# Splitting the expert weights on ScalarE and VectorE in an unrolled expert stage, and another order in the tail of the text steps

## The chip, the core and the metric

The kernel runs on one core of a Trainium2 chip. The core has five engines that work side by side and meet only at semaphores: TensorE (PE, matmuls; PEld is its weight load), VectorE (DVE), ScalarE (ACT), GpSimd (POOL) and SyncE (SP, which here issues nearly all DMA transfers). SP executes its transfers' issues in program order, so a wait on SP holds back every issue behind it. The metric is the device time of one execution in microseconds (us). The profile shows one execution; its span runs from the first to the last instruction.

## The reference, cut to what matters

Four parts follow one another: an attention-free transformer over image tokens, a text encoder of four layers, an additive-attention layer over both, and a mixture of eight experts. The change touches the text encoder and the experts. Every matrix product is in float32.

```python
# text encoder: 8 sequences of 128 tokens, d = 256, 16 heads, 4 layers
def _block(h, p):
    Q, K, V = (heads(wq), heads(wk), heads(wv))
    attn = jax.nn.softmax(jnp.einsum('bhqk,bhlk->bhql', Q, K) / np.sqrt(KD), axis=-1)
    out = jnp.einsum('bhql,bhlv->bhqv', attn, V).transpose(0, 2, 1, 3).reshape(B, n, d) @ wc
    h = _layernorm(h + out, gg1, e1)
    ff = jax.nn.relu(h @ w1 + bb1) @ w2 + bb2
    return _layernorm(h + ff, gg2, e2)
...
# experts: N = 3072 tokens, 8 experts, 2 per token, capacity 960 rows per expert
exp_batches = jnp.einsum('nec,nd->ecd', sec_mask, xf)
h = jax.nn.gelu(jnp.einsum('ecd,edh->ech', exp_batches, c_fc), approximate=False)
exp_out = jnp.einsum('ech,ehd->ecd', h, c_proj)
out = jnp.einsum('nec,ecd->nd', cb, exp_out)
```

## The kernel before

**The stages.** Each phase is a block with one instruction stream per engine, written by hand; nothing is scheduled by a tool. What runs when follows from the order in each stream and from the semaphore waits.

**The text stage** has eight steps (two halves of the batch, `G = 4` sequences each, times four layers), unrolled. Step t's attention is interleaved with the feed-forward part of step t-1. In the last quarter of a step, its tail, the first work of step t+1 is put between the last pieces of step t: `h_columns(t+1, j)` transposes the rows of sequence j on TensorE into PSUM bank 6, `h_out` on ScalarE copies them to `hT`, `v_rows(t+1, j)` multiplies them with Wv into bank 7, `v_out` copies that out, and `qk_columns(t+1, dc)` makes K and Q for all four sequences (`k_out` on VectorE, `q_out` on ScalarE). Since `h_columns` has one bank and `v_rows` another, each `h_columns` waits for the copy of the one ahead of it, and each `v_rows` for the copies of its own columns and of the `v_rows` before. `out_project(t, 3)` and `h1_columns(t, 3)` finish step t, and `scores(t+1, 0)` opens the next one; it waits for `q_done` and `k_done`.

**The expert stage** has 16 steps, two half batches of 480 rows for each of eight experts. Step n is: `columns(n)` (TensorE transposes the rows of x, 8 matmuls), `up(n)` (48 matmuls of 480 columns), the gelu on ScalarE, `down(n)` (four output tiles of 24 matmuls each). A float32 product is made of three products of float32r parts, so every operand is split into a high part (a rounded copy) and a low part (the rest): x on VectorE (`columns_out`), the gelu on ScalarE and VectorE (`split_gelu`), the weights on GpSimd (`split`). TensorE's order is `up(n+1)`, `columns(n+2)`, `down(n)`; VectorE's is `split_gelu(n+1)`, `columns_out(n+2)`, `rows_out(n)`. `rows_out(n)` copies the four tiles of `down(n)` out of two banks, so the third tile of `down(n)` waits for the first copy (`ye_done`). All engines run these steps in loops of four steps, with the last four behind the loop.

**The transfers.** `w_raw` (WS) holds the raw weights of one expert, two transfers of 1 MB. SP's step n first issues, where n is even, both weight transfers of expert n/2 (they wait for `w_hi`, that the raw weights ahead are split), then the rows of step n (480 KB), and last the store of the result of step n-2, which waits for `ye_done`. So the rows of step n stand behind the store of step n-3. Expert 0's weights are loaded and split in the router stage already (`first_w`).

**The end.** When all results are stored, GpSimd gathers two rows per token, 48 indirect transfers, VectorE adds them, SP stores the output.

## Time and profile before

| what | value |
|---|---|
| runs | 1610.41, 1611.79, 1615.99 us, median 1611.79 |
| the profiled execution | 1615.94 us, span 1613.7 us, 2.2 us outside the span |
| TensorE busy | 1271.1 us, 79% of the span, mean granted clock 0.880 |
| VectorE, ScalarE, GpSimd busy | 828.3, 463.4, 281.8 us |
| text steps | from the first `h_columns` at 140.52 us; the tails of steps 0 to 6 begin at 212.92, 285.98, 359.04, 433.75, 508.51, 583.27 and 656.33 us |
| expert stage | first transfer issued at 1126.48 us, last matmul over at about 1543.65 us |
| gathers and output | from there to the end of the span |

The profiled execution is 4.15 us above the median of the runs. A time that the prediction takes off is taken off both.

### The profile page before, as it was taken

The page shows a single profiled execution, that of the slowest core. Times are in us where ns is not written, and L with a number is a line of the kernel's source. Part 1 is how long each engine was busy: PE and PEld are TensorE (multiplying, and loading weights), DVE is VectorE, ACT ScalarE, POOL GpSimd, SP SyncE. Part 2 cuts the span into 40 slices and gives each one's busy share as a digit, 9 for nine tenths or more (in the row PEclk, how much of TensorE's full clock was granted, in tenths as well). Part 3 has the DMA queues.
Part 4 walks back from the last instruction along what each step waited for, and adds up shares of the span by engine and source line. Part 5 has one row for each costly group of instructions (what it writes and reads, how often), then busy time and mean ns, then how long its engine had stood idle before and what let it go on. Part 6 is the DMA issues. An engine that isn't in the chain of part 4 may idle for free. (4 is left out here: it accounts for less than half of the span.)

```text
span 1613.7 us, 19810 instructions
## 1 busy us (share of the span) xinstructions
PE 1271.1 (79%) x7115; PEld 917.7 (57%) x7115; DVE 828.3 (51%) x1797; ACT 463.4 (29%) x1009; POOL 281.8 (17%) x253
## 2 busy tenths in 40 slices
PE   5885789999999999997688885800798989989920
PEld 3653456564646566564454553700698888988920
DVE  2785446574646465553477776320535444454323
ACT  1111233433343433332022221300433334243300
POOL 2000001010101010010100001065303331233046
PEclk9896689999999999998799998555799999999965
DMA  3062000003002100000000001422212323123034
GB/s 85 20 196 49 1 1 1 1 1 95 1 1 84 12 1 1 1 1 0 1 1 0 0 1 65 183 72 96 77 53 74 101 76 101 37 88 93 22 111 148
DMA packets 58440, 78.75 MB, mean 49 GB/s; under 512 B 10752, under 2 KB 50816, under 8 KB 57856
## 3 DMA queue, kind: packets, MB, share of 16 engines
q1 hardware_dynamic: 51792, 63.83, 13.4%
q0 software_dynamic: 4992, 13.64, 2.8%
q8 instruction: 44, 0.72, 0.2%
q10 hardware_dynamic: 1584, 0.33, 0.1%
q14 instruction: 28, 0.23, 0.0%
HBM read 52.62 MB, written 25.17 MB: 48 GB/s over the span
## 5 line engine op out<-in xcount | busy, mean ns | idle before, releaser
L1612 DVE TENSOR_TENSOR gelu_lo<-gelu_raw,gelu_hi 128x480 fp32r<-128x480 f32 x128 | 123.1, 969 | 105.1 <-ACT gelu_hi L1587 105.1
L1559 PE MATMUL banks<-w_proj_hi,gelu_hi 128*120 128x256 f32 x512 | 148.8, 291 | 0.0
L1559 PE MATMUL banks<-w_proj_hi,gelu_lo 128*120 128x256 f32 x512 | 147.4, 288 | 0.0
L1559 PE MATMUL banks<-w_proj_lo,gelu_hi 128*120 128x256 f32 x512 | 146.9, 287 | 0.0
L857 DVE TENSOR_REDUCE neg_max<-banks 128x8 f32<-128x1024 f32 x64 | 78.2, 1223 | 127.8 <-PE banks L564 127.8
L622 PE MATMUL banks<-h1T,w 128*128 128x512 f32 x256 | 130.2, 641 | 0.5 <-ACT h1T L766 0.5
L1585 ACT ACTIVATE gelu_raw<-banks 128x480 f32<-128x480 f32 x128 | 73.0, 570 | 190.5 <-PE banks L1548 178.6
L633 PE MATMUL banks<-w,ff1T 128*128 128x256 f32 x512 | 121.4, 384 | 0.8 <-ACT ff1T L772 0.8
L1548 PE MATMUL banks<-x_expertT_hi,w_fc_hi 128*128 128x480 f32 x256 | 99.5, 389 | 8.7 <-DVE x_expertT_lo L1606 6.8
L633 PEld LDWEIGHTS banks<-w,ff1T 128*128 128x128 f32 x512 | 94.5, 190 | 17.8 <-issue 4.6
L1538 PE MATMUL banks<-consts,x_expert 120*128 120x120 f32 x128 | 19.4, 304 | 105.4 <-DMA x_expert<-dispatched 105.4
L1548 PE MATMUL banks<-x_expertT_hi,w_fc_lo 128*128 128x480 f32 x256 | 99.6, 389 | 0.0
L1548 PE MATMUL banks<-x_expertT_lo,w_fc_hi 128*128 128x480 f32 x256 | 99.1, 387 | 0.0
L1559 PEld LDWEIGHTS banks<-w_proj_lo,gelu_hi 128*120 128x120 f32 x512 | 97.5, 190 | 0.0
L1559 PEld LDWEIGHTS banks<-w_proj_hi,gelu_hi 128*120 128x120 f32 x512 | 97.4, 190 | 0.0
L1559 PEld LDWEIGHTS banks<-w_proj_hi,gelu_lo 128*120 128x120 f32 x512 | 97.0, 190 | 0.0
L762 ACT ACTIVATE probsT<-banks 128x512 f32<-128x512 f32 x128 | 69.5, 595 | 88.2 <-PE banks L582 88.2
L578 PE MATMUL banks<-qT_masked,kT 32*128 32x256 f32 x512 | 84.7, 421 | 9.7 <-ACT shiftT L754 9.7
L1596 DVE COPY y_rows<-banks 120x256 f32<-120x256 f32 x64 | 27.1, 423 | 120.4 <-PE banks L1559 120.4
L1051 PE MATMUL banks<-a_w,a_gT 128*128 128x512 f32 x192 | 88.0, 604 | 0.0
L496 POOL TENSOR_TENSOR txt_rs<-txt_ve,consts 128x1 f32<-128x1 f32 x32 | 17.6, 549 | 376.1 <-DVE txt_ve L876 376.1
L564 PE MATMUL banks<-kT_masked,qT 32*128 32x256 f32 x512 | 77.8, 424 | 1.8 <-ACT qT_masked L747 1.8
(216 smaller groups left out, 2440.3 us busy)
## 6 DMA issues: line engine op xcount, KB each, us to landing
w<-in_L_txt_W SPq DMA_DIRECT2D x8, 1024.0 KB, 8.5
w_raw<-in_L_ffn_c_fc SPq DMA_DIRECT2D x8, 1024.0 KB, 7.9
w_raw<-in_L_ffn_c_proj SPq DMA_DIRECT2D x8, 1024.0 KB, 11.1
dispatched<-zeros SPq DMA_DIRECT2D x4, 1920.0 KB, 12.6
x_expert<-dispatched SPq DMA_DIRECT2D x16, 480.0 KB, 6.7
expert_out<-y_rows SPq DMA_DIRECT2D x16, 480.0 KB, 3.9
out<-hidden SPq DMA_DIRECT2D x24, 128.0 KB, 1.9
tok_x<-in_x SPq DMA_DIRECT2D x8, 256.0 KB, 3.5
```

What stands on the lines that cost most here:

```text
L564: last = nc.tensor.matmul(ps[:, BA + x, c * 256:(c + 1) * 256], QT[r:r + 32, c, j * P:(j + 1) * P], K2[r:r + 32, c, j, :, :].rearrange("p ...
L578: nc.tensor.matmul(ps[:, BB + x, c * 256:(c + 1) * 256], KT[r:r + 32, c, j * P:(j + 1) * P], Q2[r:r + 32, c, j, :, :].rearrange("p e l -> ...
L622: last = nc.tensor.matmul(ps[:, BD[m % 2], :], w_of(t)["w1"][:, c, m * P:(m + 1) * P], h1T[:, c, :], start=(c == 0), stop=(c == DC - 1))
L633: last = nc.tensor.matmul(ps[:, BD[j % 2], 0:D], F1T[:, m, j * P:(j + 1) * P], w_of(t)["w2"][:, m, :], start=(m == 0), stop=(m == MC - 1))
L762: nc.scalar.activation(PR[:, n % 2, x, :], ps[:, BB + x, :], ACT.Exp).then_inc(g["exp_done"], 1)
L857: ch.link(nc.vector.tensor_reduce(out=NM[:], in_=ps[:, BA:BA + 2, :].rearrange("p b (i l) -> p (b i) l", i=4), op=ALU.max, axis=AX.X, nega ...
L1051: last = nc.tensor.matmul(ps[:, (6 if j == 1 else 0) + i, :], GT[:, j, c, :], W[:, c, 2 * i:2 * i + 2, :].rearrange("p i n -> p (i n)"), s ...
L1548: last = nc.tensor.matmul(ps[:, FCB[m % 4], 0:HALF], FC[slot][x][:, c, m * P:(m + 1) * P], XT[y][:, h, c, :], start=((c, x, y) == (0, 0, 0 ...
L1559: last = nc.tensor.matmul(ps[0:CT, 5 + t % 2, 0:D], GH[x][:, h, m, t * CT:(t + 1) * CT], PJ[slot][y][:, m, :], start=((m, x, y) == (0, 0, ...
L1585: nc.scalar.activation(G4[:, m % 4, :], ps[:, FCB[m % 4], 0:HALF], ACT.Gelu).then_inc(g["gelu_done"], 1)
L1596: nc.vector.tensor_copy(YO[:, h, t, :], ps[0:CT, 5 + t % 2, 0:D]).then_inc(g["ye_done"], 1)
L1612: nc.vector.tensor_tensor(out=GH[1][:, h, m, :], in0=G4[:, m % 4, :], in1=GH[0][:, h, m, :].bitcast(F32), op=ALU.subtract).then_inc(g["g_s ...
```

## The change

Two parts that have nothing to do with each other.

In the expert stage the loops are gone: every engine's 16 steps are written out. GpSimd splits no weights. The weights of the next expert are cut into four pieces of 128x512 for each of the two matrices; after every second gelu of an odd step n ScalarE makes the high part of one piece of `c_fc` of expert (n+1)/2 (`weight_hi`) and VectorE its low part (`weight_lo`); in an even step n it is `c_proj` of expert n/2. There are new semaphores, `fc_hi`, `fc_lo`, `pj_hi`, `pj_lo`. SP issues the rows of step n as soon as step n-2 has transposed its own, the two weight transfers apart and each behind rows, and the store of step n-4 last.

In the text stage `h_columns` uses bank 7, and `v_rows` uses banks 6 and 1 in turn, so that it waits only for the copy two before. In the tail a transposition now stands ahead of the `v_rows` that it used to follow, `v_rows(t+1, 2)` and `(t+1, 3)` stand together, `out_project(t, 3)` comes ahead of `qk_columns(t+1, 0)`, and VectorE does `residual1(t, 3)` ahead of `k_out(t+1, 0)` and `norm1(t, 3)` ahead of `k_out(t+1, 1)`. `qk_columns` waits at its start for all `v_done` and `ht_done`.

```diff
-                pe.wait_ge(g["v_done"], START + G * t + j)
+                pe.wait_ge(g["v_done"], START + G * t + j - 1)
...
             def qk_columns(t, dc):
+                pe.wait_ge(g["v_done"], START + G * t + G)
+                pe.wait_ge(g["ht_done"], START + G * t + G)
                 for i, bank in ((1, BA + dc), (0, BD[dc])):
-                    if i == 0 and dc == 1:
-                        pe.wait_ge(g["v_done"], START + G * t + G)
...
                 if more:
+                    h_columns(t + 1, 1)
                     v_rows(t + 1, 0)
-                    for j in (1, 2):
-                        h_columns(t + 1, j)
-                        v_rows(t + 1, j)
+                    h_columns(t + 1, 2)
+                    v_rows(t + 1, 1)
                 values(t, 7)
                 h1_columns(t, 2)
                 if more:
                     h_columns(t + 1, 3)
+                    v_rows(t + 1, 2)
                     v_rows(t + 1, 3)
+                out_project(t, 3)
+                if more:
                     qk_columns(t + 1, 0)
-                out_project(t, 3)
-                if more:
                     qk_columns(t + 1, 1)
                 h1_columns(t, 3)
...
+            def rows_in(n):
+                if n >= 2:
+                    sp.wait_ge(g["xe_tr"], START + 2 * n - 2)
+                sp.dma_start(XE[:, n % 2, :, :], xd[n]).then_inc(g[f"xe_loaded{n % 2}"], 16)
+
+            def weights_raw(x, which):
+                if x > 1:
+                    sp.wait_ge(g[("fc_lo", "pj_lo")[which]], START + PIECES * (x - 1))
...
+            for n in range(STEPS):
+                rows_in(n)
+                if n % 2 == 1 and 1 <= (n - 1) // 2 < E:
+                    weights_raw((n - 1) // 2, 0)
+                if n % 2 == 0 and 1 <= (n - 2) // 2 < E:
+                    weights_raw((n - 2) // 2, 1)
+                if n >= 4:
+                    store(n - 4)
...
-                    nc.gpsimd.tensor_copy(hi, WS[:, x, :]).then_inc(g["w_hi"], 1)
...
-                    nc.gpsimd.tensor_tensor(out=lo, in0=WS[:, x, :], in1=hi.bitcast(F32), op=ALU.subtract).then_inc(g["w_hi"], 1)
...
+            def weight_hi(n, i):
+                made = piece(n, i)
+                if made is None:
+                    return
+                x, which, raw, hi, lo = made
+                if i == 0:
+                    act.wait_ge(g[f"ew_loaded{which}"], START + 16 * x + 16)
...
+                nc.scalar.activation(hi, raw, ACT.Copy).then_inc(g[("fc_hi", "pj_hi")[which]], 1)
...
+                    if m % 2 == 1:
+                        weight_hi(n, m // 2)
...
+                dve.wait_ge(g[("fc_hi", "pj_hi")[which]], START + PIECES * (x - 1) + i + 1)
+                nc.vector.tensor_tensor(out=lo, in0=raw, in1=hi.bitcast(F32), op=ALU.subtract).then_inc(g[("fc_lo", "pj_lo")[which]], 1)
```

SP's stream in the expert stage, before: one pass of the loop's first two steps (`ISA` rows set registers; `expert_out` is the store of a result).

```order
L187 ISA [waits w_hi]
L187 DMA w_raw<-in_L_ffn_c_fc 128x2x1024
L188 DMA w_raw<-in_L_ffn_c_proj 128x8x256
L1479 ISA
L1480 ISA [waits xe_tr]
L1480 DMA x_expert<-dispatched 120x4x256
L1485 ISA
L1486 ISA [waits ye_done]
L1486 DMA expert_out<-y_rows 120x4x256
```

The same stream after, from the rows of step 4 on.

```order
L1484 DMA x_expert<-dispatched 120x4x256 [waits xe_tr]
L1492 DMA w_raw<-in_L_ffn_c_proj 128x8x256
L1496 DMA expert_out<-y_rows 120x4x256 [waits ye_done]
L1484 DMA x_expert<-dispatched 120x4x256 [waits xe_tr]
L1490 DMA w_raw<-in_L_ffn_c_fc 128x2x1024 [waits fc_lo]
L1496 DMA expert_out<-y_rows 120x4x256 [waits ye_done]
L1484 DMA x_expert<-dispatched 120x4x256 [waits xe_tr]
L1492 DMA w_raw<-in_L_ffn_c_proj 128x8x256 [waits pj_lo]
```

The rows of x moved from behind both weight transfers to ahead of one, and the store from between two steps' rows to four steps back.

VectorE's stream in one expert step before (`gelu_lo` is `split_gelu`, `x_expertT` is `columns_out`, `y_rows` is `rows_out`).

```order
L1612 TENSOR_TENSOR gelu_lo<-gelu_raw,gelu_hi 128x480 [waits g_hi,down_mm]
L1612 TENSOR_TENSOR gelu_lo<-gelu_raw,gelu_hi 128x480 [waits g_hi] x7
L1603 CAST x_expertT_hi<-banks 128x480 [waits xe_tr,fc_mm]
L1603 CAST x_expertT_hi<-banks 128x480 [waits xe_tr]
L1606 TENSOR_TENSOR x_expertT_lo<-banks,x_expertT_hi 128x480 [waits xt_hi] x2
L1596 COPY y_rows<-banks 120x256 [waits down_mm,y_stored0]
```

The same after, from the fifth gelu of an odd step on.

```order
L1634 TENSOR_TENSOR gelu_lo<-gelu_raw,gelu_hi 128x480 [waits g_hi] x2
L1628 TENSOR_TENSOR w_fc_lo<-w_raw,w_fc_hi 128x512 [waits fc_hi]
L1634 TENSOR_TENSOR gelu_lo<-gelu_raw,gelu_hi 128x480 [waits g_hi] x2
L1628 TENSOR_TENSOR w_fc_lo<-w_raw,w_fc_hi 128x512 [waits fc_hi]
L1617 CAST x_expertT_hi<-banks 128x480 [waits xe_tr,fc_mm]
L1617 CAST x_expertT_hi<-banks 128x480 [waits xe_tr]
L1620 TENSOR_TENSOR x_expertT_lo<-banks,x_expertT_hi 128x480 [waits xt_hi] x2
L1610 COPY y_rows<-banks 120x256 [waits down_mm,y_stored0]
```

Four instructions on the weights came in among the eight of `split_gelu`, and the last of them stands ahead of `columns_out` and `rows_out`.

TensorE's stream in the tail of a text step, before (`hidden` rows are `h_columns`, `w_qkv,hT` rows with 256 columns are `v_rows`, L597 `values(t, 7)`, L611 `h1_columns`, L553 `qk_columns`, L605 `out_project`, L564 `scores`).

```order
L545 MATMUL banks<-w_qkv,hT 128x256 x2
L536 MATMUL banks<-consts,hidden 128x128 x2
L545 MATMUL banks<-w_qkv,hT 128x256 x2
L597 MATMUL banks<-probsT,v_ones 32x4x32 x8
L611 MATMUL banks<-consts,z 128x128 x2
L536 MATMUL banks<-consts,hidden 128x128 x2
L545 MATMUL banks<-w_qkv,hT 128x256 x2
L553 MATMUL banks<-hT,w_qkv 128x512 x4
L605 MATMUL banks<-w_c,heads_outT 128x256 x2
L553 MATMUL banks<-hT,w_qkv 128x512 x4
L611 MATMUL banks<-consts,z 128x128 x2
L564 MATMUL banks<-kT_masked,qT 128x256 x4
```

The same tail after.

```order
L537 MATMUL banks<-consts,hidden 128x128 x2
L546 MATMUL banks<-w_qkv,hT 128x256 x2
L598 MATMUL banks<-probsT,v_ones 32x4x32 x8
L612 MATMUL banks<-consts,z 128x128 x2
L537 MATMUL banks<-consts,hidden 128x128 x2
L546 MATMUL banks<-w_qkv,hT 128x256 x4
L606 MATMUL banks<-w_c,heads_outT 128x256 x2
L554 MATMUL banks<-hT,w_qkv 128x512 x8
L612 MATMUL banks<-consts,z 128x128 x2
L565 MATMUL banks<-kT_masked,qT 128x256 x4
```

Ahead of `v_rows(t+1, 3)` there now stands other work than the transposition that it needs, and `out_project(t, 3)` moved ahead of both halves of `qk_columns`.

## Rows read from the trace of the kernel before

**Rows 1.** The page's chain that ended last: shares by line.
```profile
PE banks L1559 12%; PE banks L1548 6%; DMA x_expert<-dispatched 4%; POOL w_raw L1526 2%; DMA w_raw<-expert_out,gather_at 1%; PE banks L1538 1%; DVE gelu_lo L1612 1%; SPq L188 1%; DMA expert_out<-y_rows 0%; DVE hidden L1627 0%; DVE hidden L1629 0%; DVE y_rows L1596 0%; SPq L187 0%; SPq L1486 0%; ACT L1585 0%
```

**Rows 2.** That chain in time order: start us, length us, what.
```profile
1156.19 13.15 PE banks L1548 x48
...
1203.96 0.44 DVE y_rows L1596
...
1207.42 10.90 DMA x_expert<-dispatched
...
1218.46 1.03 PE banks L1538 x8
1219.50 12.77 PE banks L1559 x96
...
1463.55 10.79 DMA x_expert<-dispatched
...
1488.20 10.46 PE banks L1548 x48
1498.65 0.82 PE banks L1538 x8
1499.48 11.25 PE banks L1559 x96
...
1521.19 22.46 PE banks L1559 x192
```

**Rows 3.** Stretches: length, PE, PEld, DVE, ACT, POOL busy; PEclk; DMA share; GB/s.
```profile
1204.00:1219.00 15.00, 10.92 (x53) 9.16 (x52) 8.98 (x9) 9.42 (x16) 5.87 (x2) 1.00 0.71 205
1219.00:1232.00 13.00, 13.00 (x101) 13.00 (x100) 5.40 (x8) 0.00 (x0) 7.94 (x3) 0.87 0.01 2
...
1488.00:1511.00 23.00, 23.00 (x157) 21.45 (x155) 9.37 (x17) 9.43 (x16) 0.00 (x0) 1.00 0.16 43
```

**Rows 4.** Timeline, first expert steps: start us, us, engine, line; [idle before <-releaser].
```profile
1140.66 12.33 DVE L1612 TENSOR_TENSOR gelu_lo<-gelu_raw,gelu_hi 128x480 fp32r<-128x480 f32 x7 [5.54 <-ACT gelu_hi L1587]
...
1145.31 4.89 POOL L1511 TENSOR_TENSOR w_proj_lo<-w_raw,w_proj_hi 128x2048 fp32r<-128x2048 f32 x1
...
1148.43 0.98 PE L1538 MATMUL banks<-consts,x_expert 120*128 120x120 f32 x8
1150.81 0.57 ACT L1585 ACTIVATE gelu_raw<-banks 128x480 f32<-128x480 f32 x1 [3.59 <-DVE gelu_lo L1612]
...
1156.19 0.76 PE L1548 MATMUL banks<-x_expertT_hi,w_fc_hi 128*128 128x480 f32 x1 [6.78 <-DVE x_expertT_lo L1606]
```

**Rows 5.** Timeline from `up(14)` to `down(13)`, steps that nothing disturbs.
```profile
1489.57 0.57 ACT L1585 ACTIVATE gelu_raw<-banks 128x480 f32<-128x480 f32 x1 [17.95 <-PE banks L1548]
...
1499.93 0.66 DVE L1612 TENSOR_TENSOR gelu_lo<-gelu_raw,gelu_hi 128x480 fp32r<-128x480 f32 x1 [0.65 <-ACT gelu_hi L1587]
...
1501.64 1.21 DVE L1606 TENSOR_TENSOR x_expertT_lo<-banks,x_expertT_hi 128x480 fp32r<-128x480 f32 x2
...
1505.10 0.42 DVE L1596 COPY y_rows<-banks 120x256 f32<-120x256 f32 x1 [1.92 <-PE banks L1559]
```

**Rows 6.** Timeline: ScalarE and VectorE splitting expert 0's weights, in the router stage.
```profile
1049.15 1.89 ACT L1360 ACTIVATE w_proj_hi<-w_raw 128x2048 fp32r<-128x2048 f32 x1
...
1058.03 2.31 DVE L1427 TENSOR_TENSOR w_fc_lo<-w_raw,w_fc_hi 128x2048 fp32r<-128x2048 f32 x1
```

**Rows 7.** Timeline, tail of the fifth text step.
```profile
510.67 1.13 PE L545 MATMUL banks<-w_qkv,hT 128*128 128x256 f32 x4
510.77 1.08 ACT L762 ACTIVATE probsT<-banks 128x512 f32<-128x512 f32 x2 [1.03 <-PE banks L582]
...
512.55 1.13 PE L545 MATMUL banks<-w_qkv,hT 128*128 128x256 f32 x4 [0.53 <-ACT hT L737]
...
518.64 3.60 PE L553 MATMUL banks<-hT,w_qkv 128*128 128x512 f32 x8
...
522.94 3.60 PE L553 MATMUL banks<-hT,w_qkv 128*128 128x512 f32 x8
```

More of the change, by code:

```diff
@@ L641, in _ @@
                 h_columns(0, j)
+            for j in range(G):
                 v_rows(0, j)
@@ L775, in _ @@
                 h_out(0, j)
+            for j in range(G):
                 v_out(0, j)
@@ L1457, in expert_phase, with piece @@
     STEPS = 2 * E
-    def steps(eng, body):
-        with eng.Fori(0, STEPS // 4 - 1) as q:
-            for i in range(4):
-                body(q * 4 + i, i, q, i + 0)
-        for i in range(4):
-            body(STEPS - 4 + i, i, STEPS // 4 - 1, STEPS - 4 + i)
+    PIECES = 4
+    PW = DC * M // PIECES
+    def piece(n, i):
+        if n % 2 == 1 and (n + 1) // 2 < E:
+            x, to, which = (n + 1) // 2, FC, 0
+        elif n % 2 == 0 and n >= 2:
+            x, to, which = n // 2, PJ, 1
+        else:
+            return None
+        cols = slice(i * PW, (i + 1) * PW)
+        hi, lo = (v[:].rearrange("p c n -> p (c n)")[:, cols] for v in to[x % 2])
+        return x, which, WS[:, which, cols], hi, lo
     blk = nc.Block()
@@ L1484, in store @@
-            def store(n, h):
-                sp.wait_ge(g["ye_done"], START + n * TH + TH)
-                sp.dma_start(yd[bass.ds(n, 1)].rearrange("o p t d -> p (o t) d"), YO[:, h, :, :]).then_inc(g[f"y_stored{h}"], 16)
-            for i in range(4):
-                step(i, i, 0)
-            with sp.Fori(1, STEPS // 4) as q:
-                for i in range(4):
-                    step(q * 4 + i, i, q)
-            store(STEPS - 2, 0)
-            store(STEPS - 1, 1)
+            def rows_in(n):
+                if n >= 2:
+                    sp.wait_ge(g["xe_tr"], START + 2 * n - 2)
+                sp.dma_start(XE[:, n % 2, :, :], xd[n]).then_inc(g[f"xe_loaded{n % 2}"], 16)
@@ L1495, in _ @@
+            weights_raw(E - 1, 1)
+            for n in range(STEPS - 4, STEPS):
+                store(n)
             for i in range(NT):
@@ L1539, in columns, with up @@
                     last.then_inc(g["xe_tr"], 1)
[L1541 to L1542 removed]
+            def up(n):
+                h, e = n % 2, n // 2
+                if e == 0:
+                    pe.wait_ge(g["w_split0"], START + 1)
+                else:
+                    pe.wait_ge(g["fc_lo"], START + PIECES * e)
                 pe.wait_ge(g["xt_done"], START + 2 * n + 2)
@@ L1611, in split_gelu @@
                     dve.wait_ge(g["g_hi"], START + n * MC + m + 1)
-                    nc.vector.tensor_tensor(out=GH[1][:, h, m, :], in0=G4[:, m % 4, :], in1=GH[0][:, h, m, :].bitcast(F32), op=ALU.subtract).then_inc(g["g_split"], 1)
-            def body(n, i, q, known):
-                if not (isinstance(n, int) and n + 1 >= STEPS):
-                    split_gelu(n + 1, (i + 1) % 2)
-                if not (isinstance(n, int) and n + 2 >= STEPS):
-                    columns_out(n + 2, i % 2)
-                rows_out(n, i % 2, q * 2 + i // 2)
-            columns_out(0, 0)
-            split_gelu(0, 0)
-            columns_out(1, 1)
-            steps(dve, body)
+                    nc.vector.tensor_tensor(out=GH[1][:, n % 2, m, :], in0=G4[:, m % 4, :], in1=GH[0][:, n % 2, m, :].bitcast(F32), op=ALU.subtract).then_inc(g["g_split"], 1)
+                    if m % 2 == 1:
+                        weight_lo(n, m // 2)
+            columns_out(0)
+            split_gelu(0)
+            columns_out(1)
+            for n in range(STEPS):
+                if n + 1 < STEPS:
+                    split_gelu(n + 1)
+                if n + 2 < STEPS:
+                    columns_out(n + 2)
+                rows_out(n)
             for i in range(NT):
```

120 lines of the change are left out of this document (59 added, 61 removed).

## The prediction

> **What bounds the kernel now.** I read three views, in this order. The chain of work that ended last comes first: it says which engine to look at, and in what part of the span. Its largest shares are TensorE's `down` and `up` of the expert stage, but the third is a transfer, the rows of x, with 4% of the span [rows 1]. So the expert stage is bound by TensorE with something recurring between. The chain in order of time shows what recurs [rows 2]: when the last copy of a `down` is over (1203.96), SP issues the store, two weight transfers and only then the rows of the next even step (1207.42); these land 10.90 us later, behind 2 MB of weights, and `columns` starts at 1218.46. This piece stands in the chain six times, the last at 1463.55, for steps 4, 6, 8, 10, 12 and 14. The busy times by stretch say what it costs TensorE at that place: 10.92 of 15.00 us busy, 4.08 idle, while undisturbed steps have 23.00 of 23.00 at granted clock 1.00 [rows 3]. The idle time is not the whole price. The `down` behind the wait takes 12.77 us where an undisturbed one takes 11.25, and `columns` 1.03 where it takes 0.82 [rows 2]: in the stretch behind the pause the granted clock is 0.87, so a part of it ran at the lower of TensorE's two levels, 1.2 GHz [rows 3].
>
> The clean price of the stage follows from rows 2. From `up(1)`, at 1156.19, there are left: that `up` at 13.15, 14 more at 10.46, 14 `columns` at 0.82, 16 `down` at 11.25. The sum is 13.15 + 146.44 + 11.48 + 180.00 = 351.07 us. The last `down` is over at 1521.19 + 22.46 = 1543.65, which is 387.46 after 1156.19. The six waits cost 387.46 - 351.07 = 36.4 us, 6.1 each.
>
> The timeline shows a seventh loss, at the start [rows 4]. While GpSimd splits expert 1's weights, seven low parts of the gelu take VectorE 12.33 us, against 0.66 for one when GpSimd is idle [rows 5]. ScalarE stands still for 3.59 us, `columns_out(1)`, queued behind the low parts, is late, and TensorE waits 6.78 us for it.
>
> In the text tail TensorE waits 0.53 us for the `hT` copy before `v_rows` 1, 2 and 3 [rows 7], in each of the seven tails; the trace has them alike.
>
> **The change, part by part.**
>
> Rows of x. They are issued when `columns(n-2)` is over, two full steps ahead (45 us), where a landing takes 10.9 at worst in these rows. The wait is covered; without cover it would be back at 6.1 us. Gain 36.4.
>
> Weight transfers. The raw `c_fc` goes out behind one transfer of rows at the end of `columns(2x-1)`. It is first needed by the piece after the second gelu of `up(2x-1)`. Between lie a `down`, 11.25, and two gelu pairs, about 4 (the first gelu starts 1489.57 - 1488.20 = 1.37 after `up` [rows 5]). That gives 15 us for 1.5 MB. Now 2.5 MB are there 13.9 us after the last copy (1203.96 + 0.44 to 1207.42 + 10.90 [rows 2]), the issues included. I cost it at nothing. SP's store of step n-4 waits for a `down` that ends before the next rows can go, so it holds back nothing late. The same holds for `c_proj`.
>
> Pieces on ScalarE. There are four per step in 14 steps. One is 128x512. A 128x2048 copy took 1.89 [rows 6] and bounds it above; below, a 128x480 gelu took 0.57 [rows 5]. Between them in proportion to the columns I take 0.63. ScalarE is busy 9.43 of 23 us in an undisturbed step [rows 3], and becomes about 12. Four such pieces take 2.52 where one long copy takes 1.89, 0.63 more per step, 8.8 us in 14 steps; on an engine that is half idle this costs nothing. The Trainium skill has a rule against such cutting: its page Perfetto Trace Analysis (section Optimizing Scalar/DVE Operations) says that grouping and larger operations can raise throughput if the engine is saturated. By that rule the 8.8 us would be lost, if ScalarE were saturated; the row has it busy 41% of the time.
>
> Pieces on VectorE. The bounds are 0.66 for 480 columns [rows 5] and 2.31 for 2048 [rows 6]; I take 0.69. VectorE goes from 9.4 to about 12.2 of 23. What counts is not its load but what stands behind the pieces. In rows 5 the last low part starts 11.7 us after `up(14)` does, `columns_out` ends at 14.65, and the first copy of `rows_out`, 0.42 long, can be over at 15.1. The third tile of `down(13)` needs that copy 16.9 after the start of `up` (10.46 + 0.82 + two tiles of 2.81). With pieces, ScalarE's last high part comes 0.8 to 1.0 later: three pieces of 0.63 in a stream that has 10.46 / 8 = 1.31 per gelu and uses 9.43 / 8 = 1.18. The last weight piece puts 0.65 more ahead of `columns_out`. The copy ends 16.5 to 16.7 after the start of `up`. The cover is 0.2 to 0.4 us and thin: each 0.1 more per piece eats it. I take 0; the other end, pieces mispriced by 0.3 each, is 1 us in 14 steps, 14 us.
>
> GpSimd's splits go. Nothing else of GpSimd moves; it waits for the last stores, as before. At the start the low parts now follow the gelu. In rows 5 `columns_out` is over 14.65 after `up` began, that is 4.2 after `up` ended; the next `up` could start 0.1 later. `up(0)` ended at 1148.43 [rows 4], so `up(1)` starts at 1152.75 and not at 1156.19: gain 3.4. With half the pause `up(1)` should lose less at the lower clock than now (13.15 - 10.46 = 2.69): between 0 and 2.7 I take 0.7.
>
> Unrolling. TensorE's instructions of the last four steps stand behind the loop already and run at 10.46 and 11.25 [rows 2]. I cost it at nothing.
>
> Text tail. The three waits go: 3 x 0.53. One shorter wait takes their place: `h_columns(t+1, 2)` needs the copy of sequence 1, which on ScalarE stands behind the two exps, over at 510.77 + 1.08 = 511.85, when TensorE is there at 512.02 (512.55 - 0.53) [rows 7]. The copy ends at about 512.2, or 0.38 of the old wait if its start-up counts too. That leaves 1.2 net. `v_rows` 2 and 3 back to back, and transpositions that hand over to work that is ready, add up to 0.4. Behind the second half of `qk_columns` (522.94) nothing gets shorter, so the end of the tail moves with it. I take 1.5 per tail (1.2 to 1.8), seven tails: 10.5 (8.4 to 12.6). In the first step the new order has as many waits as the old, 0.
>
> The sum: 36.4 + 3.4 + 0.7 + 10.5 = 51.0 us. The profiled execution would go from 1615.94 to 1564.9, and the median of the runs, 4.15 lower, from 1611.79 to **1560.8 us**.
>
> **The rivals.**
>
> Late copies. The thin cover is gone, and every `down` with weight pieces ahead of its copies waits at its third tile for up to 1 us. For it: 0.4 us is less than four pieces can be mispriced by. Against it: the durations come from like shapes. Time: 3 to 14 us above, 1564 to 1575.
>
> The tail gives nothing. `out_project` now stands ahead of all of `qk_columns`, so if the heads of sequence 3 come late the whole of it waits, and the new wait at the start of `qk_columns` takes the rest. The move takes from the heads the cover that the first half of `qk_columns` gave them, some 3.4 of the 4.30 us from 518.64 to 522.94 [rows 7]. Against it: two `v_rows` and a transposition still stand between. Time: 1560.8 + 10.5 = 1571.
>
> The weights are late. If a raw matrix lands later than 15 us after its rows were issued, ScalarE stands, the low parts and the copies with it, and the six waits come back in part: for 4 us in each of seven experts 28 us, 1589. Against it: rows 2.
>
> Slower: the clock does not hold. The stage becomes an unbroken run of 350 us, where rows 2 show 55 at a stretch (1488.20 to 1543.65). If TensorE's granted clock fell to the lower level again and again, each fall would cost what a pause costs now, 1.5 to 2.7 us in the block behind it [rows 2]. It decides when there is such a loss in each of the 31 `up` and `down` blocks left: 31 x 1.65 = 51 us. At two losses in each it would be 1612 + 51 = 1663. Against it: the granted clock is 1.00 where nothing pauses, and the lower level shows behind the pause [rows 3].
>
> **How the numbers follow.** Forecast as summed: 0.66. Late copies 0.17, no gain in the tail 0.08, late weights 0.06, clock 0.02, something unnamed 0.01. The range leaves out the weights and the clock and goes a little beyond the late copies above; below it takes the tail at 12.6, the start at its upper bounds and a faster landing of the first rows, some 6 us in all, and the spread of the runs (about 3): 1552 to 1577. This kernel's runs can tell 0.3%, 5 us, from no change. Even the late weights, at 1589, are faster by more than that; the clock alone is on the other side, and the unnamed is split: faster 0.97, within 0.3% 0.01, slower 0.02.
>
> **What the profile after should show.** In the chain no rows of x between steps 1 and 15; TensorE 100% busy from `up(1)` on, about 351 us, at clock 1.00 but for the first microseconds; `gelu_lo` at 0.66 throughout, GpSimd idle until the gathers. The first copy of a `down` just ahead of its third tile: if TensorE waits there for `y_rows`, the cover was mispriced. In the tail one wait for `hT` in place of three, and text steps 1.2 to 1.8 shorter. Gaps of TensorE before `columns`, or ScalarE waiting for `w_raw`, would prove the transfers wrong; a clock below 1.00 without a pause ahead of it, the last rival.

## The result, and the profile after

The changed kernel runs in 1550.08 us, the median of four runs (1548.22 to 1550.43), beside 1611.78 for the kernel before (1610.41 to 1615.99): a ratio of 0.9609, 95% interval 0.959 to 0.9628. The prediction was 1560.8, with a range from 1552 to 1577. So it is faster, as forecast, and by 10.7 us more than forecast; the time lies 1.9 us below the range.

The profiled execution took 1550.27 us, span 1548.5, against 1615.94 and 1613.7: 65.7 us less. The chain of the page, by line, answers to [rows 1]: the rows of x, third with 4% before, now have 0%.

```profile
PE banks L1562 12%; PE banks L1547 11%; POOL w_raw L1522 2%; DMA w_raw<-expert_out,gather_at 1%; PE banks L1533 1%; DMA x_expert<-dispatched 0%; DMA expert_out<-y_rows 0%; DVE hidden L1649 0%; DVE hidden L1651 0%; DVE y_rows L1610 0%; POOLq L1517 0%
```

The chain in time order, at the start of the expert stage (start, length, what), answers to [rows 2, 4]:

```profile
1103.35 4.89 DMA x_expert<-dispatched
...
1112.08 12.01 PE banks L1547 x48
1124.08 0.82 PE banks L1533 x8
1124.91 3.48 issue
1128.38 12.25 PE banks L1547 x48
1140.63 0.82 PE banks L1533 x8
1141.46 11.26 PE banks L1562 x96
1152.72 10.46 PE banks L1547 x48
```

Behind the second `up`, which starts at 1128.38 and takes 12.25, the pieces are `up` 10.46, `columns` 0.82 and `down` 11.25, one straight behind the other. The stretches of the stage (columns as in [rows 3]) confirm it to the end:

```profile
1103.35:1128.38 25.03, 14.69 (x64) 12.43 (x65) 9.97 (x16) 10.08 (x17) 0.00 (x0) 0.77 0.34 82
1128.38:1478.65 350.27, 350.25 (x2368) 327.24 (x2368) 169.92 (x295) 160.90 (x296) 0.00 (x0) 1.00 0.28 81
```

TensorE is busy 350.25 of 350.27 us, at granted clock 1.00. The stage, from the first issue of rows to the end of the last `down`, went from 417.17 us (1126.48 to 1543.65) to 375.30: 41.9 us less. Of these the start, up to `up(1)`, gives 4.7 (29.71 to 25.03), and the rest 37.2 (387.46 to 350.27).

The next rows show VectorE in an odd step, where the prediction feared for the cover of the copies. The `up` beside it began at 1175.25, and the third tile of `down` could begin at 1192.17:

```profile
1187.97 0.69 DVE L1628 TENSOR_TENSOR w_fc_lo<-w_raw,w_fc_hi 128x512 fp32r<-128x512 f32 x1
...
1189.70 1.21 DVE L1620 TENSOR_TENSOR x_expertT_lo<-banks,x_expertT_hi 128x480 fp32r<-128x480 f32 x2
1190.83 0.41 DVE L1610 COPY y_rows<-banks 120x256 f32<-120x256 f32 x1
1192.17 0.42 DVE L1610 COPY y_rows<-banks 120x256 f32<-120x256 f32 x1 [0.92 <-PE banks L1562]
```

The first copy of `rows_out` is over at 1191.24, 0.93 us before it is needed.

TensorE's timeline shows the same tail of the text steps as [rows 7]:

```profile
496.17 0.39 PE L537 MATMUL banks<-consts,hidden 128*128 128x128 f32 x2
...
498.60 1.03 PE L546 MATMUL banks<-w_qkv,hT 128*128 128x256 f32 x4
499.93 0.41 PE L537 MATMUL banks<-consts,hidden 128*128 128x128 f32 x2 [0.30 <-ACT hT L740]
500.18 1.03 PE L546 MATMUL banks<-w_qkv,hT 128*128 128x256 f32 x4
501.13 1.07 PE L598 MATMUL banks<-probsT,v_ones 128*32 128x128 f32 x16
...
502.63 1.89 PE L546 MATMUL banks<-w_qkv,hT 128*128 128x256 f32 x8
504.36 1.03 PE L606 MATMUL banks<-w_c,heads_outT 128*128 128x256 f32 x4
505.22 7.03 PE L554 MATMUL banks<-hT,w_qkv 128*128 128x512 f32 x16
...
514.10 1.13 PE L565 MATMUL banks<-kT_masked,qT 32*128 32x256 f32 x8 [1.63 <-ACT qT_masked L750]
515.16 1.98 PE L623 MATMUL banks<-h1T,w 128*128 128x512 f32 x4
```

One wait of 0.30 for `hT` is left of three of 0.53. From the tail's first transposition to `scores` it is 17.93 us (496.17 to 514.10), and to the next step's first `out_project` 37.26. Before, from 508.51, `scores` came after 20.01, and in the tails with an undisturbed clock that `out_project` after 39.34. So a tail is 2.08 us shorter, seven tails 14.6. The `up` block behind `scores` shows TensorE's clock: 1.98 us here, but 3.65 in the tail below. TensorE idled 1.62 us ahead of `scores`, and in the stretch around it the granted clock is 0.79 on average: a part of it ran at the lower level, 1.2 GHz, and not at 2.4.

```profile
441.44 1.13 PE L565 MATMUL banks<-kT_masked,qT 32*128 32x256 f32 x8 [1.62 <-ACT qT_masked L750]
442.51 3.65 PE L623 MATMUL banks<-h1T,w 128*128 128x512 f32 x4
```

```profile
440.00:448.00 8.00, 6.55 (x19) 2.76 (x19) 1.57 (x3) 2.86 (x7) 0.00 (x0) 0.79 0.00 0
```

A tail with such a fall of the clock is 1.65 to 1.7 us longer. Before, four of the seven had one, the one of [rows 7] among them; now two.

The whole difference of the two executions, added up: expert stage 41.9, seven tails 14.6, two falls fewer 3.4, the first text step 3.1 (from the first `h_columns` to the first tail 69.33 us instead of 72.40), and some 2.7 in code that is the same in both (the end of the text stage and what lies between it and the experts, the phases ahead, the gathers). That makes 65.7. The runs below sort these into what belongs to the change and what to the one execution.

### The profile page after: what moved, and what is told of

It is laid out like the page before. It is cut to its first block and busy times, and to the rows that moved or that the text cites. A ratio compares the mean times of both kernels' runs of the same rounds, so it can differ in the third digit from the quotient of the medians.

```text
span 1548.5 us, 19288 instructions
## 1 busy us (share of the span) xinstructions
PE 1242.7 (80%) x7115; PEld 900.5 (58%) x7115; DVE 823.0 (53%) x1853; ACT 481.0 (31%) x1063; POOL 187.0 (12%) x225
## 5 line engine op out<-in xcount | busy, mean ns | idle before, releaser
L1562 PE MATMUL banks<-w_proj_hi,gelu_hi 128*120 128x256 f32 x512 | 144.2, 282 | 0.0
L1562 PE MATMUL banks<-w_proj_hi,gelu_lo 128*120 128x256 f32 x512 | 143.3, 280 | 0.0
L1562 PE MATMUL banks<-w_proj_lo,gelu_hi 128*120 128x256 f32 x512 | 142.9, 279 | 0.0
L1634 DVE TENSOR_TENSOR gelu_lo<-gelu_raw,gelu_hi 128x480 fp32r<-128x480 f32 x128 | 84.3, 659 | 89.9 <-ACT gelu_hi L1599 89.9
L623 PE MATMUL banks<-h1T,w 128*128 128x512 f32 x256 | 126.7, 626 | 0.5 <-ACT h1T L769 0.5
L765 ACT ACTIVATE probsT<-banks 128x512 f32<-128x512 f32 x128 | 69.5, 595 | 88.1 <-PE banks L583 88.1
L1522 POOL DMA_INDIRECT w_raw<-expert_out,gather_at x48 | 45.7, 952 | 400.3 <-DMA expert_out<-y_rows 385.9
L1562 PEld LDWEIGHTS banks<-w_proj_lo,gelu_hi 128*120 128x120 f32 x512 | 93.1, 182 | 0.0
L1562 PEld LDWEIGHTS banks<-w_proj_hi,gelu_lo 128*120 128x120 f32 x512 | 93.0, 182 | 0.0
L1562 PEld LDWEIGHTS banks<-w_proj_hi,gelu_hi 128*120 128x120 f32 x512 | 92.8, 181 | 0.0
```

Source lines behind the costliest of these rows:

```text
L623: last = nc.tensor.matmul(ps[:, BD[m % 2], :], w_of(t)["w1"][:, c, m * P:(m + 1) * P], h1T[:, c, :], start=(c == 0), stop=(c == DC - 1))
L765: nc.scalar.activation(PR[:, n % 2, x, :], ps[:, BB + x, :], ACT.Exp).then_inc(g["exp_done"], 1)
L1522: pool.indirect_dma_start(out=GA[:, i % R, k, :], out_offset=None, in_=s["yd"], in_offset=bass.IndirectOffsetOnAxis(ap=GI[:, k * NT + i:k ...
L1562: last = nc.tensor.matmul(ps[0:CT, 5 + t % 2, 0:D], GH[x][:, h, m, t * CT:(t + 1) * CT], PJ[e % 2][y][:, m, :], start=((m, x, y) == (0, 0, ...
L1634: nc.vector.tensor_tensor(out=GH[1][:, n % 2, m, :], in0=G4[:, m % 4, :], in1=GH[0][:, n % 2, m, :].bitcast(F32), op=ALU.subtract).then_in ...
```

## The experiments

Each kernel is given by the median of its runs and by its ratio to the kernel before on the same chip, with the 95% interval of that ratio. The runs come from more than one chip, and the medians of the kernel before on them lie between 1611.0 and 1615.0 us. So a difference of a few us between two of the medians below says little by itself and is read together with the traces.

### Each half alone

The first kernel has the expert stage as changed and the text stage as before; the second has it the other way round. No other edits.

> The new expert stage behind the old text stage. Theory A (the two halves of the change add up, and the text half is worth about 20 us, not the 10.5 that the prediction gave it): the expert stage alone gives 41.9 us of the trace, so 1611.8 - 41.9 = 1569.9, between 1568.5 and 1571.5. Rival B (the text half is worth the predicted 10.5 and the rest of the 61.7 comes from the expert stage or from what follows it): 1560.5, between 1559 and 1562. The profile also shows one more execution of the old text stage: by A its tails (first h_columns to the next out_project(0)) are again 39.3 us long, and the clock falls ahead of scores in several of its seven tails; by rival C (the falls of the profiled run of before were chance) in two or fewer.

> The new text stage ahead of the old expert stage. Theory A: 1611.8 - 19.8 = 1592.0, between 1590 and 1594, with the waits for rows of x in the expert stage as before. Rival B: 1611.8 - 10.5 = 1601.3, between 1600 and 1603. In the trace both say that the first h_columns to the next out_project(0) takes 37.3 us instead of 39.3; A says that the first text step is some 3 us shorter too.

Measured: the expert stage alone 1572.66, ratio 0.9739 (0.9725 to 0.9754); the text stage alone 1593.18, ratio 0.9868 (0.9851 to 0.9885). The product of the two ratios is 0.9610, that of the whole change 0.9609. The halves add up; of 1611.8 us they are 42 and 21. Theory A stands and B falls: the text half is worth twice what the prediction gave it. The 1572.66 lies 1.2 us above A's range, on a chip where the kernel before took 1615.0; the expert stage in its trace takes 375.3 us, as in the changed kernel. In the second kernel the rows of x come behind the weights as before, two of its waits in the chain:

```profile
1182.97 10.45 DMA x_expert<-dispatched
...
1232.03 10.37 DMA x_expert<-dispatched
```

The first kernel settles two things by its trace. Its tails, in the old order, are 39.34 again, with a fall of the clock in four of seven, the same four as in the profile of before (the third, fourth, fifth and seventh): not chance, so rival C falls. But its first text step, in the old order too, takes 69.56 us, not 72.40, and in a third trace of the old text stage, that of the kernel with early rows further on, it takes 65.98. So the 3.1 us of the first step were that one execution of before, and no gain of the change. The same holds for the stretch of identical code from the last `out_project` to the experts' first `columns`: it takes between 390.45 and 393.93 us in the traces.

### What in the tail's order gives the gain

Two kernels undo the order and keep the banks: one puts back the whole order of the tail, the other only `out_project`. This part, on TensorE and likewise on ScalarE, is in the first alone:

```diff
-                    h_columns(t + 1, 1)
                     v_rows(t + 1, 0)
-                    h_columns(t + 1, 2)
-                    v_rows(t + 1, 1)
+                    for j in (1, 2):
+                        h_columns(t + 1, j)
+                        v_rows(t + 1, j)
...
-                    v_rows(t + 1, 2)
                     v_rows(t + 1, 3)
```

The other part, which is in both kernels, is this one, with VectorE's `k_out` of each half ahead of `residual1` and of `norm1` again:

```diff
-                out_project(t, 3)
                 if more:
                     qk_columns(t + 1, 0)
+                out_project(t, 3)
+                if more:
                     qk_columns(t + 1, 1)
```

> The changed kernel with the order of before in the tails of TensorE, ScalarE and VectorE; the new banks and the new order ahead of the first step stay. Theory A (the order is what shortens the tail): the seven tails are 2.1 us longer each and the granted clock falls ahead of scores more often: 1550.1 + 14.6 + 0 to 3.3 = 1565 to 1568. Rival D (the second bank for the values' rows is what shortens it, and the order gives little): under 1554.

> The changed kernel with the last out_project of a step back between the two halves of qk, and VectorE's order of before for the last residual, norm and copies of K. The transpositions, the values' rows and the banks stay as changed. Theory A (out_project covers the wait for the copy of the last values' rows ahead of qk, and its early place lets h1 come before the scores): the scores start at +18.5 to +18.9 us instead of +17.9, TensorE waits 0.4 to 0.5 ahead of qk and for h1 ahead of the scores, and seven tails cost 4 to 7 us, more falls of the clock up to 5: 1554 to 1560. Rival (the transpositions ahead of the values' rows carry the whole gain, as the prediction's sum had it with three waits removed): 1549 to 1552.

Measured: with the old order 1580.03, ratio 0.9771 (0.9752 to 0.979), which neither theory had: it is 7.4 us more than the old tail with the old banks behind the same expert stage (1572.66). Its `scores` start at +20.75 us, 0.74 later than in the old kernel, and six of the seven tails show falls of the clock. Two of its five runs took 1575.3, and no trace shows what differed in them; they too are above the 1571.2 to 1572.9 of the old tail with the old banks. The timeline of one tail:

```profile
523.14 3.70 PE L554 MATMUL banks<-hT,w_qkv 128*128 128x512 f32 x8 [0.47 <-ACT v_ones L743]
...
532.76 0.44 PE L612 MATMUL banks<-consts,z 128*128 128x128 f32 x2 [1.62 <-DVE z L884]
533.13 1.13 PE L565 MATMUL banks<-kT_masked,qT 32*128 32x256 f32 x8
```

The wait that the change put at the start of `qk_columns` is bare here: 0.47 us for the copy of the last `v_rows`. That part of the prediction's second rival was right as a mechanism. The new banks by themselves give nothing. That the new order needs them is read from the waits in the code; no run has the new order with the old banks. With `out_project` alone put back, 1555.26, ratio 0.9649 (0.9631 to 0.9666), within the expected range, and `scores` start at +18.81:

```profile
507.43 3.70 PE L554 MATMUL banks<-hT,w_qkv 128*128 128x512 f32 x8 [0.47 <-ACT v_ones L745]
...
517.05 0.44 PE L612 MATMUL banks<-consts,z 128*128 128x128 f32 x2 [1.63 <-DVE z L887]
```

The same 0.47 is bare, and `h1`, which comes from the later `out_project`, is late for 1.63 us. So the tail goes from 20.01 (before) over 20.75 (banks) to 18.81 (transpositions ahead of the values' rows) and 17.93 (`out_project` ahead of `qk_columns`, where it fills the wait for the copy and brings `h1` forward; VectorE's order moves along with it, and no run tells the two apart).

### The falls of the clock in the tail

Ahead of `scores` TensorE waits 1.63 us for ScalarE's masked copies of Q. Two kernels put matmuls with unused results there, on operands that are ready: three in the one that is shown, a single one in the other. A third takes most of the wait away.

```diff
                 h1_columns(t, 3)
                 if more:
+                    for _ in range(3):
+                        nc.tensor.matmul(ps[:, BB, :], w_of(t + 1)["qkv"][:, 0, 0, 0:P], hT[:, 0, :], start=True, stop=True)
                     scores(t + 1, 0)
```

> The changed kernel with three more matmuls of 512 columns (0.43 us each, results not used) in the bank of the scores by key, between the last h1_columns of a tail and the scores of the next step, where TensorE otherwise waits 1.6 us. Theory E (the granted clock falls in the next step because TensorE idles there): the falls in the tails are gone (none of seven, two of seven in the changed kernel's profile), and the time is 1546 to 1549. Rival F (the falls have another cause, or the matmuls delay the scores): two or more falls as before, and 1550 to 1553; over 1553 if the scores wait for the extra matmuls.

> One extra matmul of 512 columns in place of three, 0.9 us as the run with three showed, in an idle time of 1.63 us. Theory E (the granted clock falls because TensorE idles ahead of the scores; the run with three lost its gain because 2.7 us did not fit): no fall in any of the seven tails, scores at +17.9 us as without it, and 1545 to 1548. Rival F (even one matmul ahead of the scores delays them, or 0.7 us of idle is still enough for falls): 1549 to 1553.

Measured: three matmuls 1555.20, ratio 0.9634 (0.962 to 0.9649); one matmul 1545.53, ratio 0.9582 (0.9559 to 0.9604). None of the seven tails of either has a fall. The falls go as theory E has it, and the time is above 1553 as F has it for matmuls that delay the scores. The three were mispriced in the expectation: a float32 matmul of 512 columns shows as two in the trace. The three take 2.7 us, and `scores` start at +18.81 instead of +17.93:

```profile
512.94 2.74 PE L730 MATMUL banks<-hT,w_qkv 128*128 128x512 f32 x6
515.61 1.13 PE L565 MATMUL banks<-kT_masked,qT 32*128 32x256 f32 x8
```

One fits, and `scores` stay at +17.92:

```profile
509.68 1.02 PE L729 MATMUL banks<-hT,w_qkv 128*128 128x512 f32 x2
511.47 1.13 PE L565 MATMUL banks<-kT_masked,qT 32*128 32x256 f32 x8 [0.76 <-ACT qT_masked L751]
```

So the idle time ahead of `scores` is what the clock falls after. The two falls that went are worth 3.3 us, and the time is 4.6 lower; the rest is within what identical code differs by. The better cure is to have no wait:

```diff
             def q_out(t, dc):
                 act.wait_ge(g["qk_mm"], START + 4 * t + 2 * dc + 2)
-                nc.scalar.activation(QT[:, dc, :], ps[:, BD[dc], :], ACT.Copy, scale=float(KD) ** -0.5)
+                nc.scalar.activation(QT[:, dc, :], ps[:, BD[dc], :], ACT.Copy, scale=float(KD) ** -0.5).then_inc(g["q_done"], 1)
+
+            def q2_out(t, dc):
                 for e in range(2):
...
-                last.then_inc(g["q_done"], 1)
+                last.then_inc(g["q2_done"], 1)
...
-                    for dc in range(DC):
-                        q_out(t + 1, dc)
+                    q_out(t + 1, 0)
+                    q2_out(t + 1, 0)
+                    q_out(t + 1, 1)
                 h1_out(t, 3)
+                if more:
+                    q2_out(t + 1, 1)
```

On TensorE, not shown here, the scores by key and the first two `up` blocks wait for `q2_done`.

> The changed kernel with one more step in the tail's order: the scores of the next step wait for the plain copy of Q alone, and the two masked copies of its second half stand behind the copy of the last h1 on ScalarE; the scores by key and the first two up blocks wait for the masked copies. In the changed kernel the scores start 1.2 us after K and the plain Q are there. Theory A (the end of a tail is the chain qk, copy of Q, scores): each of seven tails is 1.0 to 1.2 us shorter, the idle time ahead of the scores falls from 1.63 to about 0.5, and with it go the falls of the granted clock (two or three of seven, 1.67 each): 1550 - 7 to 8 - 2 to 5 = 1537 to 1542. Rival: the next wait (h1 for the feed-forward blocks, the shifts of the scores) takes the gain: 1548 to 1551.

Measured: 1538.53, ratio 0.9533 (0.9511 to 0.9555), and no fall in any tail. `scores` start at +16.77, 1.16 earlier:

```profile
506.10 1.13 PE L565 MATMUL banks<-kT_masked,qT 32*128 32x256 f32 x8 [0.47 <-ACT qT L752]
```

Seven times 1.16 is 8.1, two falls 3.3, together 11.4; the time is 11.5 lower than the changed kernel's.

### The rows of x, and who splits the weights

The old kernel with the rows of x issued ahead of the weights, and nothing else:

```diff
+                sp.wait_ge(g["xe_tr"], START + 2 * n - 2)
+                sp.dma_start(XE[:, h, :, :], ...)
                 if h == 0 and not (isinstance(n, int) and n == 0):
                     sp.wait_ge(g["w_hi"], START + 4 * e)
                     load_expert(sp, s, e)
-                sp.wait_ge(g["xe_tr"], START + 2 * n - 2)
-                sp.dma_start(XE[:, h, :, :], ...)
```

> The kernel before with one edit: the rows of x are issued ahead of the two weight transfers. GpSimd still splits the weights, in loops, and the store of two steps back still stands ahead of the next rows. Theory G (the six waits for rows come from their place behind 2 MB of weights alone): the waits go, 36 of the 41.9 us of the expert stage: 1575 to 1579 beside 1611.8 to 1615. Rival H (GpSimd's splits, which slow VectorE's low parts up to eight times, come to bear when the wait for rows no longer covers them): TensorE waits for copies or columns instead, 2 to 4 us for each of seven experts, 1590 to 1605.

Measured: 1588.20, ratio 0.9871 (0.9837 to 0.9904), between the theories. Two of its six runs took 1598.0 and 1601.5, which no trace explains; the profiled one took 1586.59. In the chain behind the start no rows of x are left: the six waits are gone, as G has it. The stage takes 394.0 us (1120.93 to 1514.90) and not 417.2. But GpSimd's splits come to bear, at the start and at two of the other six experts. Four pieces of the chain: the low parts of the first `up`, then `up(1)`, further on one low part, and the half of `down` that waited:

```profile
1134.88 15.66 DVE gelu_lo L1612 x7
...
1153.85 13.19 PE banks L1548 x48
...
1304.11 5.06 DVE gelu_lo L1612
...
1311.81 7.48 PE banks L1559 x48
```

The low part of 5.06 us, which takes 0.66 undisturbed, lies beside GpSimd's own split:

```profile
1303.75 4.91 POOL L1511 TENSOR_TENSOR w_fc_lo<-w_raw,w_fc_hi 128x2048 fp32r<-128x2048 f32 x1
```

The low part ends 0.51 us after the split. From the `up` of that step to the next it is 27.52 us (1291.77 to 1319.29) and not 22.53; the second such place costs 4.9 (27.43, 1386.92 to 1414.35), so 9.9 for both. The start is 32.9 instead of 25.0, and `up(1)` 0.9 longer. 7.9 + 9.9 + 0.9 = 18.7, by which the stage is longer than the changed one. Against the kernel before, the six waits of 36.4 are gone, the start is 3.2 longer and the two collisions are new: 36.4 - 3.2 - 9.9 = 23.3, where the stage is 23.2 shorter. So the early rows alone give 36 us, and the splits on GpSimd would have taken 13 of it back; beside the stage as changed they cost 18.7, and in the kernel before the waits for rows had partly covered that. The Trainium skill's page SBUF — State Buffer (section Who interferes with whom) says that a VectorE instruction with two inputs in SBUF contends with a GpSimd instruction that reads SBUF. The row of 5.06 us beside the split of 4.91 agrees.

This kernel still has its loops of four steps, and where no split collides TensorE runs through them without a gap, in five steps of 22.54 us:

```profile
1179.08:1291.77 112.69, 112.69 (x762) 105.19 (x761) 47.91 (x80) 47.73 (x81) 27.05 (x8) 1.00 0.29 82
```

So writing the steps out is worth nothing to TensorE there. The later store and the weight transfers set apart have no run of their own.

The changed kernel with each matrix split in one piece behind the eighth gelu:

```diff
-    PIECES = 4
+    PIECES = 1
...
-                    if m % 2 == 1:
-                        weight_hi(n, m // 2)
+                weight_hi(n, 0)
```

> The changed kernel with each weight matrix split in one piece of 128x2048 behind the eighth gelu of its step, on ScalarE and VectorE as in the changed kernel. Theory (late copies, as the prediction's first rival; the cover is 0.93 us in the profile of the changed kernel): ScalarE's long copy ends 1.9 and VectorE's 4.2 us after the last gelu, the copies of down's first tile come 2.6 us later than now, 1.7 more than the cover, in each of 14 steps: 1550 + 24 = 1574, or more if the clock falls in the pauses. Rival (fewer, larger instructions cost no more, since ScalarE saves 0.6 us per step): 1548 to 1552.

Measured: 1576.19, ratio 0.9768 (0.9745 to 0.9791), 26.1 us more than the changed kernel; 24 were expected. VectorE's long piece stands ahead of the columns and the copies, and `down` waits for the copy at its third tile in each of 14 steps. Here are VectorE's piece, the first matmul of the third tile in two steps that follow each other, and the stretch over 13 of these waits:

```profile
1192.16 2.29 DVE L1627 TENSOR_TENSOR w_fc_lo<-w_raw,w_fc_hi 128x2048 fp32r<-128x2048 f32 x1 [1.15 <-ACT w_fc_hi L1589]
```

```profile
1172.67 0.38 PE L1562 MATMUL banks<-w_proj_hi,gelu_hi 128*120 128x256 f32 x1 [1.62 <-DVE y_rows L1609]
...
1197.10 0.38 PE L1562 MATMUL banks<-w_proj_hi,gelu_hi 128*120 128x256 f32 x1 [1.61 <-DVE y_rows L1609]
```

```profile
1150.00:1500.00 350.00, 328.94 (x2215) 305.35 (x2214) 155.96 (x237) 155.46 (x237) 0.00 (x0) 1.00 0.27 73
```

This is the prediction's first rival, brought about by the edit, and it shows the price of the missing cover: from third tile to third tile 24.43 us (1172.67 to 1197.10) where an undisturbed step has 22.53, so 1.9 a step, though the idle time in the row is 1.61. In the last row VectorE and ScalarE are busy 156 and 155 of 350 us. The rule weighed in the prediction (the Trainium skill, Perfetto Trace Analysis, Optimizing Scalar/DVE Operations) speaks of a saturated engine, which neither of them is. The same section of the Trainium skill also says that breaking up instructions may let work finish sooner where these engines are not saturated but cause gaps on others. This run bears that sentence out.

### The start of the expert stage

In the changed kernel 3.48 us of idle time are left ahead of `up(1)`: `columns_out(1)` stands behind the low parts. The kernel of the run with Q alone, with one more edit:

```diff
             columns(0)
+            columns(1)
             up(0)
-            columns(1)
...
             columns_out(0)
+            columns_out(1)
             split_gelu(0)
-            columns_out(1)
```

> The version whose scores wait for Q alone, with one more edit in the expert stage: the second half batch's rows are transposed and copied ahead of the first up block, so that they no longer stand behind the low parts of the first gelu. In the changed kernel TensorE waits 3.48 us for that ahead of up(1), and up(1) takes 12.25 where 10.46 is the undisturbed length. Theory: the first up starts 1.0 to 1.9 us later, the wait of 3.48 goes, up(1) is shorter by 0 to 1.8: 1538.5 - 1.6 to - 4.3 = 1534 to 1537. Rival (the wait moves behind up(0) to the low parts, or the first up pays it): 1537.5 to 1539.5.

Measured: 1533.81, ratio 0.9515 (0.9498 to 0.9533), 4.7 us below the run with Q alone and 0.2 below the theory's range. The two ran on different chips and their ratios' intervals overlap, but the spans of their traces differ by 5.1 us (1537.1 and 1532.0). The chain:

```profile
1100.92 1.83 PE banks L1543 x8
1102.75 21.53 PE banks L1557 x96
1124.28 0.82 PE banks L1543 x8
```

The two `up` blocks run as one, 21.53 us; from the first issue of rows to the end of `up(1)` it is 32.05 us (1092.23 to 1124.28) where it was 37.28 in the changed kernel. This is the fastest version here, 1.0% below the changed kernel and 4.9% below the kernel before.

## Why the prediction was right, and where it was wrong

Its mechanisms held in the main. It failed in the term of the text tail, which was sized too small, and in putting the granted clock in the tails at nothing; a smaller miss is the clock at the start of the expert stage.

**Rows of x: right.** Predicted 36.4. Behind the start of `up(1)` the stage lost 37.2, of which `up(1)` itself is 0.9; the rows are 36.3. The run with early rows alone, in whose chain no rows of x are left behind the start, shows that the place behind the weights was the cause.

**Weight transfers, pieces, GpSimd, unrolling: right.** ScalarE did not wait for `w_raw`, and the pieces took 0.62 on ScalarE (priced 0.63) and 0.69 on VectorE (0.69). The cover of the copies was 0.93 us and not 0.2 to 0.4: the last low part starts 12.1 us after its `up` (11.7 in [rows 5]), 0.4 later and not 0.8 to 1.0. Late copies did not happen; the run with one piece shows that they would have cost what the rival said. The clock held as well, at 1.00 over the 350 us behind the start.

**The start: right, with a part not seen.** Priced 3.4 for the wait ahead of `up(1)` and 0.7 for that `up`. From the end of `up(0)` to `up(1)`, `columns` included, it was 7.76 (1148.43 to 1156.19) and is 4.46 (1123.92 to 1128.38): 3.3 less, and `up(1)` is 0.9 shorter. The other 1.4 had no term. They are `up(0)` itself, 13.21 before and 11.84 now, here as stretches of the kernel before and of the changed one:

```profile
1135.22:1148.43 13.21, 13.21 (x49) 11.16 (x49) 7.77 (x3) 8.26 (x13) 11.59 (x4) 0.78 0.39 109
```

```profile
1112.08:1123.92 11.84, 11.84 (x48) 10.12 (x49) 3.95 (x6) 8.80 (x15) 0.00 (x0) 0.88 0.11 27
```

TensorE is busy throughout in both, so the slow low parts did not hold this `up` up; the granted clock is 0.78 and 0.88. The lower level, where matmuls start 0.40 apart instead of 0.22, lasts for the first 14 before and for 7 now. It lasts for 14 or 15 in all three traces of the old stage and for 7 to 9 in eight of the new one, so it goes with the stage and not with the one execution; what lets the clock rise sooner stays open.

**The text tail: this term failed.** "I take 1.5 per tail (1.2 to 1.8), seven tails: 10.5 (8.4 to 12.6)." It is 2.08, 14.6. The waits were counted by the idle time that stands ahead of `v_rows`, 0.53. The starts say more. These rows of the kernel before, with 510.67 and 512.55 from [rows 7], are from the same tail:

```profile
511.63 0.38 PE L536 MATMUL banks<-consts,hidden 128*128 128x128 f32 x2
...
514.43 1.13 PE L545 MATMUL banks<-w_qkv,hT 128*128 128x256 f32 x4 [0.53 <-ACT hT L737]
515.49 1.07 PE L597 MATMUL banks<-probsT,v_ones 128*32 128x128 f32 x16
...
528.16 0.44 PE L611 MATMUL banks<-consts,z 128*128 128x128 f32 x2 [1.62 <-DVE z L881]
528.52 1.13 PE L564 MATMUL banks<-kT_masked,qT 32*128 32x256 f32 x8
```

The transposition at 511.63 is followed by its `v_rows` at 512.55, 0.92 later. After the change the same pair stands 0.25 apart (499.93, 500.18). So each of the three waits cost 0.67; together 2.0, and not 1.6. The new wait was priced right, at 0.38: from `v_rows` to the transposition 1.33 (498.60 to 499.93), without a wait 0.96 (510.67 to 511.63), so 0.37. `v_rows` 2 and 3 back to back take 1.73 and not twice 0.96, which gives 0.19, and `values` follows 0.11 sooner (0.95 behind `v_rows`, 500.18 to 501.13, where it was 1.06, 514.43 to 515.49). 2.0 - 0.37 + 0.19 + 0.11 = 1.9. For the hand-overs and the two `v_rows` back to back the prediction had allowed 0.4; they are 0.19 + 0.11 and the 0.14 by which each of three waits exceeds its idle time, 0.7 together. The last 0.1 to 0.2 lie behind the second half of `qk_columns`, where the prediction had said that nothing gets shorter: before, TensorE waited there for `h1` and `scores` came 0.36 later, and now `h1` is early and the masked copies of Q are what `scores` wait for. The rest is that a sum of 1.6 was taken as 1.5.

**What had no term: the clock in the tails.** The prediction weighed the granted clock in the expert stage only. Four tails had a fall, now two, 3.4 us. That is no accident of one execution: the three traces with the old tail have four each, and the text half alone and the run with one piece, which have the changed tail, have two each. The runs with a matmul in the gap and with the early scores show that the idle time ahead of `scores` is what leads to them.

**The first text step: right.** It was costed at 0, and the traces bear that out on the whole: 72.40, 69.56 and 65.98 in the three with the old first step, 69.0 to 69.5 in the nine with the new one. The 3.1 us between the two profiles were chance of one execution, and probably most of why that execution lay 4.15 us above its median; the other executions of the kernel before have no trace.

With the sizes as measured the sum is 41.9 + 14.6 + 3.4 = 59.9, where the medians differ by 61.7. The 10.7 us by which the forecast missed are 1.4 in the expert stage (the clock in `up(0)`), 4.1 in the tails and 3.4 of the clock; the last 1.8 are within the interval of the ratio. The range missed since its lower end took the tail at 12.6 and the clock at nothing.

## What to carry to other kernels

Price a short wait on TensorE from start to start, against the same pair of instructions where it does not wait: the idle time of the row was too small, in the tails 0.53 for 0.67 and in the run with one piece 1.61 for 1.9. After a tuned pause is gone, look at what it had covered; here the splits on GpSimd came to bear behind the start only with the early rows. And a semaphore that counts two products releases its reader by the later one: counting the plain copy of Q apart gave 11.5 us for a few lines.

## What was not expected of the hardware

The granted clock falls after a wait of 1.6 us in some tails and not in others, the same ones in three traces of the old tail. It did so in six of seven tails with the old order on the new banks, four with the old kernel's tail, two in the changed kernel, and one with `out_project` put back, all with 1.62 or 1.63 us of idle time close ahead of `scores`. With 0.76, 0.47 or none it did so in none of 28 tails. In the run with one piece the pauses of 1.6 us inside `down` left the granted clock at 1.00 throughout. So the length of the pause alone does not decide; what else does stays open.
